# Self-attention of a perceiver kernel: half of the sums on TensorE, GpSimd's products on VectorE, second keys and the spectrum in the feed-forward stage

## The edit

GpSimd multiplies nothing more; VectorE makes all eight pieces of products, each in a buffer of its own. The value products are laid out with the source head outermost. The first half of the heads of each tile is summed by TensorE, as 16 matmuls with the identity that add up in PSUM, for the scores and for the values, where the sum comes out turned; VectorE sums the second half, the values by folding halves. The bias is added tile by tile, the blocks of the convolution's kernel stand between the sums, and the output projection runs by tile. The second keys move behind the output projection (two of four pieces) and behind the gate and up matmuls (two), the spectrum behind the turn of the feed-forward's output. Idle matmuls (keep_warm) stand around the last half of the first output projection, 28 and 12 of 128 columns; in three later places 4, 6 and 5 idle matmuls of 256 columns become 8, 12 and 10 of 128. All 16 stores of the kernel blocks are issued by SyncE instead of half by ScalarE, and Exp and Silu are called once ahead of where they are needed. The diff, cut to its core:

```diff
@@ -354,14 +355,14 @@
...
-            return prod[:, n // 3, :].rearrange("p (h g d) -> p h g d", h=8, g=H), q4, k4
+            return prod[:, n, :].rearrange("p (h g d) -> p h g d", h=8, g=H), q4, k4
         def value_products(n):
...
-            a4 = sc[:, t, half * 128:half * 128 + 128].rearrange("p (h g) -> p h g", g=H).unsqueeze(2)\
-                .broadcast_to([P, 8, HD, H])
-            v4 = qkvh[t][:, :, 2 * HD:3 * HD].rearrange("p g d -> p d g").unsqueeze(1).broadcast_to([P, 8, HD, H])
-            return prod[:, n // 3, :].rearrange("p (h d g) -> p h d g", h=8, d=HD), a4, v4
+            a4 = sc[:, t, half * 128:half * 128 + 128].rearrange("p (h g) -> p g h", g=H).unsqueeze(3)\
+                .broadcast_to([P, H, 8, HD])
+            v4 = qkvh[t][:, :, 2 * HD:3 * HD].unsqueeze(2).broadcast_to([P, H, 8, HD])
+            return prod[:, n, :].rearrange("p (g h d) -> p g h d", g=H, h=8), a4, v4
...
@@ -726,14 +733,19 @@
...
+                if k == 0:
+                    keep_warm(2, WARM_GATHER)
+            keep_warm(2, 12)
...
-            def project(lhs, w, n, cols, b, done, width=None):
+            def project(lhs, w, n, cols, b, done, kept=None):
...
+                    if kept is not None:
+                        pe.wait_ge(S("zT_kept"), ZT[kept, t])
                     for k in range(2):
...
@@ -772,17 +784,35 @@
...
-            pe.wait_ge(S("Kd_kept"), 8)
-            pe.wait_ge(S("keys2_in"), 16 * 6)
-            for i in range(CH // 2):
-                if i >= 2:
-                    pe.wait_ge(S("k1_kept"), 2 * (i - 1))
+            def second_keys(i, banks):
...
-                    nc.tensor.matmul(bank(4 + (2 * i + half) % 4), wk1[:, 0, :], ctxT2[:, half, cs], start=True, stop=False)
+                    nc.tensor.matmul(bank(banks[half]), wk1[:, 0, :], ctxT2[:, half, cs], start=True, stop=False)
...
-                    nc.tensor.matmul(bank(4 + (2 * i + half) % 4), wk1[rows_, 1, :], ctxT2[rows_, 2, cs],
+                    nc.tensor.matmul(bank(banks[half]), wk1[rows_, 1, :], ctxT2[rows_, 2, cs],
                                      start=False, stop=True).then_inc(S("k1_full"), 1)
+            def score_sum(n):
+                by_d = prod[:, n, :].rearrange("p (a d) -> p a d", d=HD)
+                pe.wait_ge(S("attn_step"), n // 2 + 1)
+                for d in range(HD):
+                    last = nc.tensor.matmul(bank(0)[:, n // 2 * P:(n // 2 + 1) * P], ident[:, :], by_d[:, :, d],
+                                            start=(d == 0), stop=(d == HD - 1))
+                last.then_inc(S("attn_pe"), 1)
+            def value_sum(n):
+                pe.wait_ge(S("attn_step"), n // 2 + 3)
+                for g in range(H):
+                    nc.tensor.matmul(bank(2 + n // 2)[:, 0:P], prod[:, n, g * P:(g + 1) * P], ident[:, :],
+                                     start=(g == 0), stop=(g == H - 1))
+            def turn_values(t):
+                pe.wait_ge(S("attn_z"), t + 1)
+                nc.tensor.transpose(bank(2 + t)[:, P:2 * P], z[:, t, P:2 * P], ident[:, :]).then_inc(S("zT_full"), 1)
...
@@ -793,55 +823,75 @@
...
-            pe.wait_ge(S("k1_kept"), CH)
+            pe.wait_ge(S("powers"), 2)
+            kernel_blocks(0)
+            score_sum(0)
+            kernel_blocks(1)
+            score_sum(2)
+            kernel_blocks(2)
+            kernel_blocks(3)
+            value_sum(0)
+            pe.wait_ge(S("Kd_kept"), 8)
...
                                                    wint[0:r, n, i, k * P:(k + 1) * P], identb[0:r, 0:r])
...
+            turn_values(0)
+            value_sum(2)
...
                 pe.wait_ge(S("wT_kept"), m + 1)
...
                                                wdint[:, m, i * P:i * P + r], identb[:, :])
...
+            turn_values(1)
+            pe.wait_ge(S("self_in"), 16 * 5)
+            project(zT, wout, D, 0, 0, "projected", "attn_out")
...
-            pe.wait_ge(S("K_in"), 16)
-            for k in range(2):
-                for t in range(TT):
-                    last = nc.tensor.transpose(bank(4)[:, k * D + t * P:k * D + (t + 1) * P], Kn[:, t, k * P:(k + 1) * P],
-                                               ident[:, :])
-            last.then_inc(S("Kf_full"), 1)
-            pe.wait_ge(S("dft_in"), 32)
-            pe.wait_ge(S("Kf_kept"), 1)
-            spectrum(Kt, "Kf_full")
-            pe.wait_ge(S("Kf_kept"), 3)
-            features("attn_out")
-            pe.wait_ge(S("self_in"), 16 * 5)
-            project(zT, wout, D, 0, 0, "projected")
-            features("ffn_q")
+            pe.wait_ge(S("keys2_in"), 16 * 6)
+            second_keys(0, (6, 7))
+            second_keys(1, (4, 5))
+            features("ffn_q", 3)
+            pe.wait_ge(S("wT_kept"), 6)
...
+                if i == 4:
+                    pe.wait_ge(S("k1_kept"), 4)
...
                                                 xqT[:, k, :], start=(k == 0), stop=(k == 1))
...
+            second_keys(2, (6, 7))
+            pe.wait_ge(S("k1_kept"), 6)
+            second_keys(3, (6, 7))
+            pe.wait_ge(S("K_in"), 16)
+            pe.wait_ge(S("hf_ready"), 6)
+            for k in range(2):
+                for t in range(TT):
+                    last = nc.tensor.transpose(bank(5)[:, k * D + t * P:k * D + (t + 1) * P], Kn[:, t, k * P:(k + 1) * P],
+                                               ident[:, :])
+            last.then_inc(S("Kf_full"), 1)
             pe.wait_ge(S("hq_ready"), 1)
...
-                    last = nc.tensor.matmul(bank(6)[:, m * T:(m + 1) * T], wdT[0:r, i, m * P:(m + 1) * P],
+                    last = nc.tensor.matmul(bank(0)[:, m * T:(m + 1) * T], wdT[0:r, i, m * P:(m + 1) * P],
                                             hq[0:r, i, :], start=(i == 0), stop=(i == 5))
             last.then_inc(S("down_full"), 1)
-            to_tokens(zT, 7, "down_kept")
-            features("ln3")
+            to_tokens(zT, 1, "down_kept")
+            pe.wait_ge(S("dft_in"), 32)
+            pe.wait_ge(S("Kf_kept"), 1)
+            pe.wait_ge(S("k1_kept"), CH)
+            spectrum(Kt, "Kf_full")
+            features("ln3", 2)
...
@@ -942,7 +987,7 @@
...
-            keep_warm(1, 4)
+            keep_warm(1, 8)
...
@@ -1110,62 +1155,82 @@
...
+            nc.scalar.activation(small[:, 92:93], eps[:, 0:1], ACT.Exp)
...
-            for w, a in rows_of:
-                last = nc.scalar.activation(w, w, ACT.Identity, bias=rnd[:, 0:1], scale=small[:, 16 + a:17 + a])
-            last.then_inc(S("w_rounded"), 1)
-            act.wait_ge(S("w_rounded"), 1)
-            flat_w = lambda v: v[:, :, :, :].rearrange("p n i k -> p (n i k)")
-            nc.scalar.activation(flat_w(wint), flat_w(wraw), ACT.Identity, bias=rnd[:, 1:2]).then_inc(S("wints"), 1)
-            nc.scalar.activation(wdint[:, :, :], wdraw[:, :, :], ACT.Identity, bias=rnd[:, 1:2]).then_inc(S("wints"), 1)
-            for q in range(4):
+            def round_rows(rows_):
+                for w, a in rows_:
+                    last = nc.scalar.activation(w, w, ACT.Identity, bias=rnd[:, 0:1], scale=small[:, 16 + a:17 + a])
+                last.then_inc(S("w_rounded"), 1)
+            def keep_blocks(q):
...
                     copy(Kd[:, g:g + 4, :], bank(4 + 2 * (q % 2) + half), [("Kd_full", 2 * q + half + 1)], "Kd_kept")
-            act.wait_ge(S("Kd_kept"), 8)
-            for m in range(8):
-                act.dma_start(K_by_entry[1, m], Kd[m:P:8, LA:2 * LA, LA * m:LA * (m + 1)]).then_inc(S("K_out"), 16)
+            flat_w = lambda v: v[:, :, :, :].rearrange("p n i k -> p (n i k)")
+            round_rows(rows_of[0:12])
+            keep_blocks(0)
+            round_rows(rows_of[12:14])
+            act.wait_ge(S("w_rounded"), 2)
+            nc.scalar.activation(flat_w(wint), flat_w(wraw), ACT.Identity, bias=rnd[:, 1:2]).then_inc(S("wints"), 1)
+            keep_blocks(1)
+            nc.scalar.activation(wdint[:, :, :], wdraw[:, :, :], ACT.Identity, bias=rnd[:, 1:2]).then_inc(S("wints"), 1)
             act.wait_ge(S("sc_ready"), 1)
             nc.scalar.activation(sc[:, :, :], sc[:, :, :], ACT.Exp, scale=HD ** -0.5).then_inc(S("sc_exp"), 1)
-            for c in range(CH):
-                copy(k1T[:, chunk(c)], bank(4 + c % 4), [("k1_full", c + 1)], "k1_kept")
+            keep_blocks(2)
+            keep_blocks(3)
...
+            for t in range(TT):
+                act.wait_ge(S("zT_full"), ZT["attn_out", t])
+                nc.scalar.copy(zT[:, :, t * P:(t + 1) * P], bank(2 + t)[:, 0:D].rearrange("p (m t) -> p m t", m=2))\
+                    .then_inc(S("zT_kept"), 1)
...
-            copy(Kt[:, :, :], bank(4).rearrange("p (k d) -> p k d", k=2), [("Kf_full", 1)], "Kf_kept")
-            for n in range(2):
-                copy(Kf[:, 2 * n:2 * n + 2, :], bank(6 + n), [("Kf_full", 2)], "Kf_kept")
-            keep_features(act, zT, 6, "attn_out")
+            def keep_second(i, banks):
+                for half in range(2):
```

(137 more changed lines are left out.)

## The program it belongs to

```python
qkv = (jnp.einsum('bsd,de->bse', x, W_qkv) + b_qkv).reshape(B, S, NUM_HEADS, 3 * D_K)
q, k, v = (qkv[..., :D_K], qkv[..., D_K:2 * D_K], qkv[..., 2 * D_K:])
scores = jnp.einsum('bshd,bsgd->bshg', q, k) / np.sqrt(D_K)
attn = jax.nn.softmax(scores, axis=-1)
context = jnp.einsum('bshg,bsgd->bshd', attn, v).reshape(B, S, NUM_HEADS * D_K)
...
K = 2.0 * jnp.einsum('dn,dnl->dl', dC, powers).real   # kernel of the convolution
Kf = jnp.fft.rfft(K, n=n, axis=-1)                    # its spectrum
```

## Baseline

| | before |
|---|---|
| time, median of 3 runs | 749.59 us (744.32 to 752.44) |
| the profiled execution's own time, and its span | 745.74 us, 743.9 us |
| TensorE matmul busy, share of the span | 585.8 us, 79% |
| VectorE busy, share of the span | 508.2 us, 68% |
| ScalarE busy, share of the span | 379.2 us, 51% |
| GpSimd busy, share of the span | 242.6 us, 33% |
| chain of work that ended last, by engine | PE 46%, DVE 30%, ACT 8%, DMA 6%, issue 4% |
| mean granted clock of TensorE | 0.903 |

### One profiled run, no edit

How to read it: one execution, slowest core, us unless ns; L and a number is a source line. 1 busy time by engine, 2 the same in 40 slices (tenths; PEclk the granted TensorE clock), 3 DMA queues, 4 the chain that set the end, 5 groups by cost and what they waited for, 6 DMA issues and landing times.

```text
span 743.9 us, 10541 instructions
## 1 busy us (share of the span) xinstructions
PE 585.8 (79%) x3639; PEld 398.4 (54%) x3644; DVE 508.2 (68%) x964; ACT 379.2 (51%) x651; POOL 242.6 (33%) x206
## 2 busy tenths in 40 slices
PE   5988899999998996498543985765920989779997
PEld 1355566666665663282422432222810858579997
DVE  3335788888887762687944578999489573467776
ACT  2324666666665665073241457665562314546664
POOL 7031530999700000033200000444040001069995
PEclk9999999999999999599785897887875999999999
DMA  8579144674665331804450000000000099000000
GB/s 230 83 111 123 15 52 60 72 81 59 72 68 71 98 77 50 285 5 87 114 170 1 0 0 1 0 0 0 1 0 0 7 426 424 21 0 1 1 2 16
DMA packets 33040, 53.71 MB, mean 72 GB/s; under 512 B 11870, under 2 KB 26946, under 8 KB 30794
## 3 DMA queue, kind: packets, MB, share of 16 engines
q1 hardware_dynamic: 30748, 52.88, 32.5%
q10 hardware_dynamic: 2240, 0.16, 0.2%
HBM read 37.01 MB, written 1.10 MB: 51 GB/s over the span
## 4 chain that ended last, share of the span: by engine, by line
PE 46%; DVE 30%; ACT 8%; DMA 6%; issue 4%; SPq 3%; ACTq 1%; DVEq 1%; POOL 0%; POOLq 0%
PE PS L641 9%; PE PS L633 8%; PE PS L658 7%; DVE y L1704 5%; DVE EB L1746 4%; PE PS L871 3%; PE PS L882 3%; DMA qst<-rows 3%; DVE euc L1892 2%; DVE h_part L1874 2%; DVE hw L1893 2%; ACT h_part L1108 2%; PE PS L618 2%; PE PS L579 1%; DVE euc L1891 1%
## 5 line engine op out<-in xcount | busy, mean ns | idle before, releaser
L1500 DVE TENSOR_REDUCE mxp<-PS 128x1 f32<-128x1024 f32 x128 | 150.5, 1219 | 39.4 <-PE PS L633 39.0
L1099 ACT ACTIVATE prob<-PS 128x512 f32<-128x512 f32 x256 | 139.1, 595 | 74.8 <-PE PS L641 74.3
L641 PEld LDWEIGHTS PS<-qst,kst 128*128 128x128 f32 x512 | 74.4, 188 | 42.1 <-ACT prob L1099 31.9
L641 PE MATMUL PS<-qst,kst 128*128 128x256 f32 x512 | 91.8, 299 | 6.5 <-ACT prob L1099 3.5
L633 PE MATMUL PS<-kst,qst 128*128 128x512 f32 x256 | 74.2, 410 | 5.5 <-DVE mxp L1500 2.8
L1442 POOL TENSOR_TENSOR AM<-AM,EB 128x4096 f32<-128x4096 f32 x4 | 35.4, 8860 | 130.1 <-ACT EB L1207 130.1
L658 PE MATMUL PS<-prob,vst 128*17 128x256 f32 x1024 | 67.7, 382 | 0.9 <-ACT prob L1099 0.9
L1006 PE MATMUL PS<-z_part,gu_part 128*128 128x256 f32 x432 | 60.4, 291 | 1.8 <-POOL gu_part L1452 1.6
L1704 DVE MAX8 y<-Asc 128x8 f32<-128x128 f32 x256 | 50.9, 292 | 9.4 <-ACT Asc L1182 9.4
L1006 PEld LDWEIGHTS PS<-z_part,gu_part 128*128 128x128 f32 x432 | 54.8, 194 | 2.5 <-POOL gu_part L1452 1.4
L633 PEld LDWEIGHTS PS<-kst,qst 128*128 128x128 f32 x256 | 42.8, 190 | 19.5 <-issue 7.9
(11 more groups left out here) (360 smaller groups left out, 1060.8 us busy)
## 6 DMA issues: line engine op xcount, KB each, us to landing
kst<-k_hi SPq DMA_DIRECT2D x32, 256.0 KB, 6.6
gup<-in_gupT_dram SPq DMA_DIRECT2D x4, 2048.0 KB, 24.5
kst<-k_lo SPq DMA_DIRECT2D x16, 256.0 KB, 8.5
down<-in_downT_dram SPq DMA_DIRECT2D x4, 1024.0 KB, 26.5
ctxT<-in_ctxT_dram SPq DMA_DIRECT2D x6, 512.0 KB, 6.3
ctxn<-in_ctx_dram SPq DMA_DIRECT2D x1, 3072.0 KB, 11.4
opart<-ostage SPq DMA_DIRECT2D x128, 16.0 KB, 2.2
ctxT<-in_ctxT_dram SPq DMA_DIRECT2D x1, 2048.0 KB, 9.5
```

The lines of the kernel that those rows point to most:

```text
L641: last = nc.tensor.matmul(bank(4 + j % 2)[:, u * T:(u + 1) * T], kst[:, h // 2 % STACKS, (2 * j + u) * P:(2 * j + u + 1) * P], qst[:, h % ...
L1099: nc.scalar.activation(prob[:, i % BUFS, :], bank(4 + i % 2), ACT.Exp, scale=HD ** -0.5)\
L1500: nc.vector.reduce_max(mxp[:, n, s:s + 1], PS[:, 2 * (s % 2):2 * (s % 2) + 2, :].rearrange("p a b -> p (a b)"), AX).then_inc(S("s_free"), 1)
```

## Measured

Run time went down by 3.4%.

The changed kernel takes 723.19 us, the median of four runs (720.23 to 725.39), against 749.09 us for the kernel before (744.32 to 752.44): a ratio of 0.9656 with a 95% interval of 0.9593 to 0.972, some 26 us. The profiled execution, the fastest of the four, took 720.23 us, with a span of 718.4 us against 743.9.

A forecast was written before the change was run, and what follows sets the result against it. The prediction took a chain through VectorE to bound the kernel around the change: 21.5 us less by the addition to x, about 3.5 and 1 us given back, about 2 us regained, in sum about 19 us; 731 us, range 722 to 740.

The forecast's parts named there:

- VectorE bounds the stretch, and its attention shrinks to about 35 us: Self-attention: a chain through VectorE, from 319.48 to 370.44 us before, sets the time; VectorE's work after the change takes 35 us.
- the sum of the forecast: VectorE's attention terms (bias, products, sums, folds, softmax), 35 us; over the whole kernel, gains and losses, about 19 us less.
- 16 matmuls cost up to 4.5 us, beside VectorE: Attention sums moved to TensorE: 64 matmuls in all, each 16 up to 4.5 us, running beside VectorE's work.
- 21.5: Addition to x after the output projection: from 375.76 us to about 354 us, 21.5 us less.
- the 3 allowed for them: End of the attention: 3 us for the turn, copy and projection before the addition.
- its strongest rival: TensorE matmuls on products 64 bytes apart run several times slower, delaying kernel blocks: about 747 us; within 1% got 0.09.
- Two sums and their folds leave VectorE: Attention: VectorE keeps two score sums at 2.29 us and two folds at 2.5 us each; TensorE does the other sums.
- The spectrum costs 3.5 us again, the second keys 1 us: Feed-forward stage: spectrum ahead of the next transposes, 3.27 us idle there, gives back about 3.5 us; second keys lose 1 us.
- About 2 us back from the Silu table and warmer down matmuls: Feed-forward stage: Silu table load leaves the path and the down matmuls, 3.08 us, run warmer; about 2 us regained.
- a net loss of 2.5 us: Feed-forward stage: about 3.5 us lost to the spectrum and 1 us to second keys, about 2 us regained.
- The idle matmuls stand in waits: TensorE's idle matmuls: they stand in waits; no time was counted for them.

## Looking back

### Why the prediction was right in direction and range, and 8 us too slow

The forecast was 731 us with a range of 722 to 740; the kernel takes 723.19 us instead of 749.09. **The main cause of the gain is the shorter self-attention, 17.0 us of the span's 25.5, which reaches the end only because the spectrum no longer stands ahead of the output projection.** With the spectrum alone put back the kernel took 754.9 us, slower than before the change, though part of that is a later table of the transform: the spectrum started at 378.2 us, and at 365.8 in the kernel before. The largest part of the 17.0 us, 8.4, lies in the values: two of four sums went to TensorE, and VectorE's products, laid out anew and without GpSimd beside them, took 2.29 us instead of 3.63 to 6.50. The second cause is TensorE's clock: idle matmuls in the waits of the kernel before, and nothing else, took it from 746.1 to 738.9 us, and the changed kernel, granted full clock in its feed-forward stage instead of 0.61, runs the spectrum and the feed-forward matmuls in the same times. Of these 7.2 us the trace has 2.8 within the attention, so the two causes overlap there and are not added up to a sum.

Point by point:

- *VectorE bounds the stretch, and its attention shrinks to about 35 us.* Right for VectorE's own work: from the first bias to the last value sum it took 41.6 us, 6.2 of them a wait for TensorE's score sums, and the other 35.4 are the sum of the forecast. All eight products took 2.29 us as forecast, and a fold 2.7 us instead of 2.5. GpSimd's part wasn't tried by itself: before, VectorE's products that began after GpSimd's took 4.23 and 6.50 us, against 2.29 and 3.63 without it, and the sums beside it stayed at 2.29. That GpSimd shares its memory interfaces with VectorE, with contention where VectorE reads two tensors, is stated by the Trainium skill (GPSIMD Engine Reference, 1. Specifications); those rows agree, as a sum reads one tensor. An estimate from the same rows: without GpSimd VectorE gets back 4.8 us and makes two more products, 4.6 us, so this part of the change is worth next to nothing.
- *"16 matmuls cost up to 4.5 us, beside VectorE": the step that failed.* A value sum took 3.84 us, a score sum 7.22 us, since its products lie 64 bytes apart: with neighbouring products it took 3.84 us too. With two blocks of other matmuls of 3.82 us each in the same list, TensorE became the slower engine of the score stage, VectorE waited 6.22 us, and the stage grew from 21.7 to 24.2 us. The addition to x moved by 17.0 us and not by 21.5; the turn, copy and projection behind the sums gave back 1.6 us of the 3 allowed for them. The forecast had slow matmuls on products 64 bytes apart as its strongest rival, at 747 us for a delay of the kernel blocks. The delay came, their last matmul ending at 345.7 us instead of 336.0, but only the spectrum hung on them, and it had left the path. With all score sums back on VectorE the kernel took 722.4 us: this half of the offload bought nothing that can be measured.
- *Two sums and their folds leave VectorE.* Right for the values: with those back on VectorE the kernel took 728.8 us, and x came 7.0 us later in the trace.
- *The spectrum costs 3.5 us again, the second keys 1 us.* Both too large: the durations were taken from a stretch at low clock. The spectrum took 3.62 us instead of 6.25 and fitted the gap; the second keys, with the turns for the spectrum behind them, held the down matmuls up by 0.5 us.
- *About 2 us back from the Silu table and warmer down matmuls.* Under-sized, and cut off too early. In place of a net loss of 2.5 us the feed-forward stage became 4.6 us shorter, and the first scores of the search behind it another 2.4 us, which the forecast didn't count. Idle matmuls alone gave 2.0 and 2.4 us there in the kernel before; the other 2.6 us of the feed-forward stage were not tried alone. Against the sum of the forecast the feed-forward stage came out 7.1 us better and the stages behind it 3.7 us, the attention 4.5 us worse; the remaining microsecond or two are within the spread of the runs. Errors of opposite sign thus partly cancelled: had the attention come out as forecast, the time would have been about 719 us, below the range, so that the range held is partly luck.
- *The idle matmuls stand in waits.* True of where they stand, wrong in leaving them at no effect: without the 40 around the first output projection the kernel took 728.5 us, and x came 2.3 us later in the trace. The projection to queries, keys and values took 7.31 us instead of 5.43, ahead of the list that now bounds the score stage.

Two further parts of the gain were read from the traces and not tried alone: 3.4 us between the scores and the weights, where ScalarE before had issued eight stores and loaded a table between the scores and their exponential, and the 3.7 us ahead of the first bias, where the addition by tile and the clock act together.

### What to carry to other kernels

Before work is moved to an engine, ask what that engine's own list then holds: sums on TensorE paid where VectorE never waited for them, and paid nothing where TensorE's list became the longer one. A duration read in a stretch at low clock is not the price in a stretch that the same change keeps busy; price it at the faster level and follow the clock past the last instruction that the diff touches. And look at what stands ahead of the consumer in the same list: a shorter chain is worth nothing while a late transfer, on which its result doesn't depend, is waited for first.

### What the runs showed of the hardware

- A TensorE matmul of f32 whose moving operand is read 64 bytes apart takes nearly twice as long: 7.22 us for 16 of 128 columns, 3.84 us with neighbours. VectorE's product with a stride of 192 bytes took 3.81 us instead of 2.29. That accesses within one 16-byte line of SBUF run at full speed, and each one that crosses to a new line pays a penalty, is stated by the Trainium skill (SBUF — State Buffer, Door 1: The DMA port swizzle); both pairs agree.
- Small savings elsewhere can be lost to the clock. Score sums that were shorter, or gone, left TensorE waiting, and the work behind it took 5.47 or 6.79 us instead of 3.84, at a granted clock of 0.68 or 0.53 instead of 1.00: 3.4 and 2.0 us won on VectorE were 2.2 and 1.1 us at x, and nothing measurable at the end.
- After waits of much the same length (1.58 us in the changed kernel, 1.57 us with neighbouring products) the first scores of the search ran at a granted clock of 1.00 in one run and 0.50 in the other. The wait alone doesn't tell; what else decides stays open.
- A VectorE product of two tensors that begins while GpSimd's runs lasted about as long as GpSimd's still had to run, plus its own time alone. GpSimd's first product ended at 328.31 us, and VectorE's, begun at 326.24, at 330.47, 2.16 us later. GpSimd's second ended at 356.29 us, and VectorE's, begun at 353.31, at 359.81, 3.52 us later; alone they take 2.29 and 3.63 us. VectorE's first product, begun 0.05 us ahead of GpSimd's, was not lengthened. From the timelines of VectorE and GpSimd in the kernel before:

```profile
321.59 2.29 DVE L1612 TENSOR_TENSOR prod<-qkv 128x2048 f32<-128x2048 f32 x1 [0.15 <-DVE qkv L1600]
321.64 6.67 POOL L1424 TENSOR_TENSOR prod<-qkv 128x2048 f32<-128x2048 f32 x1 [26.16 <-DVEq L1602]
323.92 2.29 DVE L1606 TENSOR_REDUCE sc<-prod 128x128 f32<-128x2048 f32 x1
326.24 4.23 DVE L1612 TENSOR_TENSOR prod<-qkv 128x2048 f32<-128x2048 f32 x1
...
347.30 8.99 POOL L1424 TENSOR_TENSOR prod<-sc,qkv 128x2048 f32<-128x2048 f32 x1 [18.99 <-DVEq L1626]
...
362.17 3.63 DVE L1635 TENSOR_TENSOR prod<-sc,qkv 128x2048 f32<-128x2048 f32 x1
```
